# A fused convolution kernel: corner blending in PSUM, one bank for transposed corners, grouped offset rounds, one expert code per pixel

**Profiler page.** The page is one execution under the profiler, slowest core; times in us unless marked ns, Lnnn a source line. Parts: engine busy times, 40 slices in busy tenths (PEclk is TensorE's granted clock), DMA queues, the critical chain, the costliest instruction groups (busy, mean ns, idle before and its releaser), DMA issues. The chain is left out here.

```text
span 3569.3 us, 65877 instructions
## 1 busy us (share of the span) xinstructions
PE 3315.9 (93%) x19896; PEld 2625.6 (74%) x19896; DVE 2813.0 (79%) x7051; ACT 1727.8 (48%) x3249; POOL 2147.8 (60%) x2312
## 2 busy tenths in 40 slices
PE   6798898888999999999899999999999999999899
PEld 3466566656777777777778777677788878788788
DVE  3588878879787888879888778788898988888643
ACT  3455555555454545454445445455455545555310
POOL 0377777767565656565556555566667767777200
PEclk9899999999999999999999999999999999999999
DMA  7899999999789999899889989899899898989301
GB/s 255 284 374 352 342 329 346 370 386 369 266 304 336 315 318 327 306 347 332 290 305 334 310 301 312 293 312 331 298 339 342 321 336 300 343 312 342 136 30 44
DMA packets 338785, 1087.62 MB, mean 305 GB/s; under 512 B 36816, under 2 KB 91632, under 8 KB 338192
## 3 DMA queue, kind: packets, MB, share of 16 engines
q0 software_dynamic: 259200, 943.83, 73.8%
q1 hardware_dynamic: 79248, 139.86, 11.0%
HBM read 1000.23 MB, written 83.33 MB: 304 GB/s over the span
## 5 line engine op out<-in xcount | busy, mean ns | idle before, releaser
L839 DVE SCALAR_TENSOR_TENSOR corners<-corners,weight 128x256 f32<-128x256 f32 x5400 | 2239.7, 478 | 459.4 <-ACT corners L457 451.5
L429 POOL DMA_INDIRECT corners<-table,entry x1800 | 1991.1, 1106 | 1013.0 <-PE p_turn L614 546.2
L629 PE MATMUL p_acc<-val,wdef 128*128 128x256 f32 x7200 | 1736.0, 385 | 16.4 <-DVE x L851 15.7
L629 PEld LDWEIGHTS p_acc<-val,wdef 128*128 128x128 f32 x7200 | 1318.5, 193 | 165.3 <-DVE x L851 16.9
L457 ACT ACTIVATE corners<-corners,small,weight 128x256 f32<-128x256 f32 x1800 | 1008.8, 594 | 422.8 <-DMA corners<-table,entry 420.8
L466 ACT ACTIVATE val<-p_turn 128x512 f32<-128x512 f32 x900 | 533.8, 593 | 1126.6 <-PE p_turn L614 1091.5
L614 PE MATMUL p_turn<-idn,corners 128*128 128x128 f32 x3600 | 594.3, 283 | 155.9 <-DVE corners L839 137.2
L614 PEld LDWEIGHTS p_turn<-idn,corners 128*128 128x128 f32 x3600 | 423.4, 145 | 348.1 <-DVE corners L839 157.6
L743 PE MATMUL p_moe<-xm,wexp 128*128 128x256 f32 x1800 | 481.1, 390 | 0.0
L743 PEld LDWEIGHTS p_moe<-xm,wexp 128*128 128x128 f32 x1800 | 326.6, 190 | 105.1 <-issue 68.3
L643 PE MATMUL p_part<-strip,woff 128*32 128x256 f32 x3024 | 269.7, 402 | 8.7 <-ACT strip L482 8.7
(11 more groups left out here) (98 smaller groups left out, 1431.6 us busy)
## 6 DMA issues: line engine op xcount, KB each, us to landing
table<-turned SPq DMA_DIRECT2D x240, 224.0 KB
corners<-table,entry POOLq DMA_INDIRECT x1800, 6.1
xin<-x_in_dram SPq DMA_DIRECT2D x20, 1280.0 KB, 10.0
x<-x_in_dram SPq DMA_DIRECT2D x20, 1280.0 KB, 10.3
out_dram<-x SPq DMA_DIRECT2D x20, 1280.0 KB, 8.0
wdef<-w_deform_dram SPq DMA_DIRECT2D x1, 2304.0 KB, 9.4
table<-strip SPq DMA_DIRECT2D x8, 168.0 KB
wexp<-w_expert_dram SPq DMA_DIRECT2D x1, 1024.0 KB, 10.6
```

What stands on the lines that cost most here:

```text
L429: nc.gpsimd.indirect_dma_start(corners[:, local % RING, :], None, tables[step.sample][:, :], bass.IndirectOffsetOnAxis(ap=entry[j][:, t, k ...
L629: mm = nc.tensor.matmul(p_acc[j % 2][:, PIX * m:PIX * (m + 1)], wdef[:, HALVES * k + h, P * m:P * (m + 1)], val[:, l % 2, h, :], start=(k ...
L839: nc.vector.scalar_tensor_tensor(out=acc, in0=corners[:, unit, CH * c:CH * (c + 1)], scalar=weight[j][:, t, k, c:c + 1], in1=acc, op0=ALU. ...
```

**Starting point.**

| engine | busy us | share of the span |
|---|---|---|
| TensorE matmul (PE) | 3315.9 | 93% |
| TensorE weight load (PEld) | 2625.6 | 74% |
| VectorE (DVE) | 2813.0 | 79% |
| ScalarE (ACT) | 1727.8 | 48% |
| GpSimd (POOL) | 2147.8 | 60% |

**Computes.**

```python
x = x + deform_conv(gn(x), offsets=conv3x3(gn(x), w_off), w_deform)   # bilinear samples at 9 moved taps
x = x + moe(gn(x), Wr, We, Ws, top_k=1)

# deform_conv: val = sum of 4 corners, each weight * gather(corner); then
# einsum("bckhw,ock->bohw", val, w_deform)
# moe: per pixel t: gate = one-hot(argmax softmax(t @ Wr)); out = gate-chosen t @ We[e] + t @ Ws
# gn: group norm over 32 groups of channels, no affine part
```

**Change tried.** The sum of the corners is no longer kept in the gathered unit in SBUF. ScalarE writes the scaled first corner into one of two PSUM banks, `p_blend[l % 2]`, which holds both tiles of a pair; VectorE adds two corners there and writes the last sum back to the unit in SBUF. Its first addition waits for both tiles of the pair to be scaled, and a scaling waits until the pair that held its bank before has been blended. The transposed corners have one PSUM bank instead of two. The parts of the offsets and the transposed table share one bank, the five offset rounds of a patch stand in one row at fixed pairs, and so do the adding of the parts and the table's transpositions. In the routing the four-way mask becomes one code per pixel: the equality with the best score is left out, TensorE spreads two tiles of codes instead of six of masks, and VectorE compares and multiplies in one scalar_tensor_tensor per expert.

```diff
 PART_ROUNDS = -(-TAPS * HALVES // QUADS)
-CHUNK_FROM, CHUNK_SLOTS = 9, 5
-PART_SLOTS = PART_ROUNDS + 2
+PART_AT = [1, 12, 16, 21, 29]
+ADD_AT = [7, 16, 17, 25, 34]
+CHUNK_AT = [3, 9, 14, 19, 24, 31]
+BLENDS = 3 * TILES
 STAT_PIX = 320
...
-def chunk_beside(l):
-    c, rest = divmod(l - CHUNK_FROM, CHUNK_SLOTS)
-    return c if rest == 0 and 0 <= c < CHUNKS else None
+def beside(slots, l):
+    return slots.index(l) if l in slots else None
+def before(slots, l):
+    return sum(at < l for at in slots)
...
-        p_turn = [pb(f"p_turn{i}", [P, HALVES * PIX]) for i in range(2)]
+        p_turn = pb("p_turn", [P, HALVES * PIX])
+        p_blend = [pb(f"p_blend{i}", [P, TILES * CH]) for i in range(2)]
         p_acc = [pb(f"p_acc{i}", [P, HALVES * PIX]) for i in range(2)]
-        p_part = pb("p_part", [P, PIX + STRIP_TILES * OFFS])
-        p_offs = p_part[:, PIX:PIX + STRIP_TILES * OFFS]
-        p_table_bank = pb("p_table", [P, CHUNK * CH])
-        p_table = p_table_bank[:, :].rearrange("p (i c) -> p i c", i=CHUNK)
-        p_route = pb("p_route", [P, 512])
-        p_logits = p_route[:, 0:TILES * EXPERTS]
+        p_strip = pb("p_strip", [P, CHUNK * CH])
+        p_part = p_strip
+        p_table = p_strip[:, :].rearrange("p (i c) -> p i c", i=CHUNK)
+        p_small = pb("p_small", [P, 512])
+        p_logits = p_small[:, 0:TILES * EXPERTS]
+        p_code = p_small[:, P:2 * P]
+        p_offs = p_small[:, 2 * P:2 * P + STRIP_TILES * OFFS]
         p_moe = pb("p_moe", [P, HALVES * PIX])
...
             "tensor": [(conv_done, 1), (mask_done, 1), (moe_done, 1)],
-            "vector": [(x1_done, 1), (xm_ready, 1), (out_ready, 1), (prepped, 1)],
+            "vector": [(x1_done, 1), (xm_ready, 1), (out_ready, 1), (prepped, 1), (blended, 2 * BLENDS)],
         }
...
         table_banks = [p_table, p_moe[:, :].rearrange("p (i c) -> p i c", i=CHUNK)]
-        part_banks = [p_part, p_acc[0]]
-        offs_banks = [p_turn[n][:, 0:STRIP_TILES * OFFS] for n in range(2)]
-        def by_expert_mask(bank):
-            return bank.bitcast(BF16).rearrange("p (e n) -> p e n", e=EXPERTS - 1)
+        part_banks = [p_acc[1], p_acc[0]]
+        offs_banks = [p_turn[:, 0:STRIP_TILES * OFFS], p_offs]
+        def spread_code(bank):
+            return bank[:, 0:PIX // 2].bitcast(BF16)
...
             def scale_corner(q, l):
-                j, k = divmod(l % PAIRS, TAPS)
+                n = PAIRS * q + l
+                l, q = l % PAIRS, q + l // PAIRS
+                j, k = divmod(l, TAPS)
+                act.wait_ge(blended, BLENDS * (n + 1) if l else BLENDS * (n + 2))
                 for t in range(TILES):
-                    local = TILES * (l % PAIRS) + t
-                    act.wait_ge(gathered[local % RING], 16 * (UNITS // RING * (q + l // PAIRS) + local // RING + 1))
-                    c = corners[:, local % RING, 0:CH]
-                    nc.scalar.activation(c, c, ACT.Identity, bias=zero,
-                                         scale=weight[j][:, t, k, 0:1]).then_inc(scaled, 1)
+                    local = TILES * l + t
+                    act.wait_ge(gathered[local % RING], 16 * (UNITS // RING * q + local // RING + 1))
+                    nc.scalar.activation(p_blend[l % 2][:, CH * t:CH * (t + 1)], corners[:, local % RING, 0:CH],
+                                         ACT.Identity, bias=zero, scale=weight[j][:, t, k, 0:1]).then_inc(scaled, 1)
             def copy_val(q, l):
...
                 b = l % PAIRS % 2
-                nc.scalar.activation(val[:, b, :, :].rearrange("p h n -> p (h n)"), p_turn[b][:, :],
+                nc.scalar.activation(val[:, b, :, :].rearrange("p h n -> p (h n)"), p_turn[:, :],
                                      ACT.Copy).then_inc(val_ready, 1)
...
                             if not (last and step.last_sample and l + 1 >= PAIRS):
                                 copy_val(q, l + 1)
-                        if step.table is not None and chunk_beside(l - 1) is not None:
-                            copy_chunk(STRIPS * step.table + s, chunk_beside(l - 1), p_table)
-                        if step.table is not None and l < PART_SLOTS * COLS and l % PART_SLOTS == PART_ROUNDS:
-                            copy_part(COLS * (STRIPS * step.table + s) + l // PART_SLOTS, p_part, part[:, :])
+                        if step.table is not None and beside(CHUNK_AT, l - 1) is not None:
+                            copy_chunk(STRIPS * step.table + s, beside(CHUNK_AT, l - 1), p_table)
+                        if step.table is not None and beside(PART_AT, l - 1) is not None:
+                            copy_part(COLS * (STRIPS * step.table + s) + beside(PART_AT, l - 1), p_part, part[:, :])
                         if step.sample is not None and not (last and step.last_sample and l + 3 >= PAIRS):
                             scale_corner(STRIPS * step.sample + s, l + 3)
...
                 n = PAIRS * q + l
                 l = l % PAIRS
-                pe.wait_ge(val_ready, START + reuse(n, l))
+                pe.wait_ge(val_ready, START + n)
                 for t in range(TILES):
-                    pe.wait_ge(blended, 6 * n + 5 + t)
+                    pe.wait_ge(blended, BLENDS * (n + 2) + 5 + t)
                     unit = (TILES * l + t) % RING
                     for h in range(HALVES):
-                        mm = nc.tensor.transpose(p_turn[l % 2][:, PIX * h + P * t:PIX * h + P * (t + 1)],
+                        mm = nc.tensor.transpose(p_turn[:, PIX * h + P * t:PIX * h + P * (t + 1)],
                                                  corners[:, unit, P * h:P * (h + 1)], idn[:, :])
                     mm.then_inc(unit_free, 1)
...
                     mm.then_inc(offs_done, 1)
-            def offset_part(q, l):
-                j, i = divmod(l, PART_SLOTS)
-                g = COLS * q + j
-                if i == 0:
-                    pe.wait_ge(part_copied, START + g)
-                if i < PART_ROUNDS:
+            def offset_part(q, j, l):
+                pe.wait_ge(part_copied, START + COLS * q + j)
+                pe.wait_ge(table_copied, START + CHUNKS * q + before(CHUNK_AT, l))
+                for i in range(PART_ROUNDS):
                     part_round(j, i, strip, p_part)
-                elif i == PART_ROUNDS + 1:
-                    add_parts(g, j, part, p_offs)
             def turn_chunk(c, strip, bank):
...
-            def table_turn(q, c):
+            def table_turn(q, c, l):
                 pe.wait_ge(table_copied, START + CHUNKS * q + c)
+                pe.wait_ge(part_copied, START + COLS * q + before(PART_AT, l))
                 turn_chunk(c, strip, p_table)
...
-                masks = by_expert_mask(expert_buffers(final, j % COLS)[2])
+                spread = spread_code(expert_buffers(final, j % COLS)[2])
                 pe.wait_ge(routed, ROUTE * (g + 1))
-                for e in range(1, EXPERTS):
-                    for t in range(TILES):
-                        mm = nc.tensor.transpose(masks[:, e - 1, P * t:P * (t + 1)],
-                                                 mask[:, t, e:e + 1].to_broadcast([P, P]), idn_bf[:, :])
+                for t in range(TILES):
+                    mm = nc.tensor.transpose(spread[:, P * t:P * (t + 1)],
+                                             code[:, t:t + 1].to_broadcast([P, P]), idn_bf[:, :])
                 mm.then_inc(mask_done, 1)
...
                         if step.table is not None and j < COLS - 1:
                             q = STRIPS * step.table + s
-                            if chunk_beside(l) is not None:
-                                table_turn(q, chunk_beside(l))
-                            if l < PART_SLOTS * COLS:
-                                offset_part(q, l)
+                            if beside(CHUNK_AT, l) is not None:
+                                table_turn(q, beside(CHUNK_AT, l), l)
+                            if beside(ADD_AT, l) is not None:
+                                if step.expert is not None:
+                                    g = COLS * (STRIPS * step.expert + s) + j
+                                    pe.wait_ge(xm_ready, START + (EXPERTS - 1) * (g + 1))
+                                add_parts(COLS * q + beside(ADD_AT, l), beside(ADD_AT, l), part, p_offs)
+                            if beside(PART_AT, l) is not None:
+                                offset_part(q, beside(PART_AT, l), l)
                         if step.expert is not None:
                             expert_part(STRIPS * step.expert + s, j, k, last)
...
                         unit = (TILES * l + t) % RING
                         if c == 1:
-                            dve.wait_ge(scaled, TILES * n + t + 1)
+                            dve.wait_ge(scaled, TILES * (n + 1))
                         else:
-                            dve.wait_ge(blended, 6 * n + 2 * (c - 2) + t + 1)
-                        acc = corners[:, unit, 0:CH]
```

(30 more changed lines are left out.)

**Estimate beforehand.** TensorE was taken as the limit where sampling, table building and experts overlap (685 of 700 us busy), DMA in the first image's sampling. Rounds 33 + code 17 - waits 3 = 47 us of 3578.6, about 3531 us, range 3492 to 3575 us.

**Outcome.** The kernel now needs 3.7% less time.

The changed kernel takes 3441.19 us (median; 3440.15 to 3442.88) against 3574.68 us: a ratio of 0.9631, 95% interval 0.9604 to 0.9659. It is 133 us faster, nearly three times the 47 us of the forecast, and outside its range. The profiled execution took 3438.7 us.

What follows compares the result with a forecast made beforehand.

Steps and rivals of the forecast that it cites:

- about the same time for each operation: Blend's scaling and adding moved to PSUM: each operation expected to take about the same time as before.
- an add a fifth longer: Slower case: adding into PSUM lengthens VectorE's operations a fifth, 583 to 700 of 700 us; kernel about 3630 us; slower 0.10.
- The stage that was taken for DMA-bound: First image's sampling, without experts: DMA at 0.98, TensorE 149 of 180 us; work taken off TensorE buys little.
- The last image: Its sampling isn't bound by TensorE alone, so only 17 of the code's 22 us were counted.
- The grouped rounds: Five offset rounds in a row on TensorE: 0.9 us a patch, 46 us for two images, counted as 33 us.
- cut to 33 us: Rounds' 46 us reduced because a 2.4 us block makes other slots shorter than VectorE's share at times.
- a lone round: Between convolution and expert product on TensorE: 2.40 us with one round, 1.73 us without, so 0.67 us each.
- The code per pixel: Two mask transposes remain of six on TensorE: 0.22 us a patch, 17 of 22 us counted.
- The waits at strip ends: Wait for both scaled tiles, and scalings waiting for the blend before at 20 strip ends: about 3 us lost.

Runs made afterwards that it cites:

- the rounds alone: Kernel before with only the five offset rounds of a patch put in one row; separate banks, masks and sum in SBUF stay: 3520.11 us, 0.985 of before.
- the code alone: Kernel before with only the code per pixel in place of the masks, two spreading transposes for six: 3579.96 us, 1.0011 of before.

**Why the prediction was right in its direction and wrong in its size.**

**The main cause, missed: the sum in PSUM frees GpSimd.** The kernel was forecast at 3531 us and took 3441 us, 133 us less than before. With the corner sum alone put back into SBUF the changed kernel took 3524 us, so 83 of the 133 us hang on the place of the sum. The forecast had put it at "about the same time for each operation" less 3 us of waits. The first half was right: VectorE's add took 478 ns before and 474 to 482 ns after. The step that failed was to look at the price of the operation on its own engine only, and so to set this term to -3 us where it measured 83 us of gain. Adds with both tensor inputs in SBUF held up some of GpSimd's gathers: these took 1106 ns on the mean before and 940 ns after, and a held gather ended 0.81 us after one of VectorE's adds had ended, mostly the last of a row. With only the second input of the adds read from SBUF again, writes to PSUM and all waits kept, gathers took 1071 ns and the kernel 3515 us. So the input's place is the main cause, not the output's and not the scaling's. The other side that the forecast named, an add a fifth longer, did not arise; its price of 117 us had also been taken on all of VectorE's 583 us, though the adds are 2239.7 of its 2813.0 us.

The Trainium skill, SBUF — State Buffer, section "SBUF: two separate sides", says that VectorE and GpSimd share a pair of ports as an exclusive lock, which a VectorE operation with two SBUF inputs takes against a GpSimd operation that reads SBUF. A gather reads its row numbers (`entry`) from SBUF. The runs agree: adds of 474 to 487 ns either way, and a mean gather of 1071 ns with the second input in SBUF and 940 ns with it in PSUM.

**The stage that was taken for DMA-bound was not.** In a late stretch of the first image the DMA engines stood at a share of 0.98, and the forecast counted nothing there. That work taken off TensorE buys little in this image was right: the rounds alone and the code alone left it 2 and 5 us longer. But with the change the share was 1.00 in that stretch and the image 36 us shorter; over most of the image the rate rose from 357 to 375 GB/s. So the share near one had not meant that no more could be moved. What set the first image before was how fast GpSimd could start gathers: 18 turns of 1.138 + 0.30 us (a turn goes from the start of one gather to that of the next) and about 2 us of preparation make 28 us of the 29.2 us that a patch took on average (700.3 us for 24). After the change the same sum gives 24 of 27.8 us, and GpSimd waits for freed units instead (127 us between 200 and 850 us, where it had been 60 us between 200 and 880 us). With GpSimd's turn lengthened from 1.24 to 1.46 us by idle additions, and VectorE untouched, this image went from 668 to 710 us, past the 700 us of before. With the sum alone back in SBUF only 18 of the 36 us went again, which fits its mean gather of 1102 ns in this image, against 1138 before; why it was shorter is open.

**The last image.** The forecast said that TensorE alone does not bind it, which was right, but named no other limit. It gained 39 us. The same lengthened turn gave 18 of them back. That turn of 1.46 us was still a little shorter than the image's mean turn before (1.18 + 0.30 us); over 432 turns this makes some 9 us more, by estimate. The rest may go with the unevenness of the holds (30 of its 450 gathers had taken over 2 us); that is argued, not shown, for no run held single gathers for long while it kept the mean.

**The grouped rounds: right, and too small.** Forecast: 0.9 us a patch, 46 us in the two TensorE-bound images, cut to 33 us for fear that a block starves the other pairs. Put in a row alone, the rounds brought 52 us; by the profiles these two images gained 57 us, 1.1 us a patch. The cut was not needed. And a lone round cost more than the 0.67 us from convolution to expert product: from convolution to convolution it was 3.80 us with one (1512.42 to 1516.22 in the trace before) against 3.03 us without (2701.64 to 2704.67), 0.77 us. Five would cost 3.85 us, where a block costs its pair 5.58 - 3.03 = 2.55 us.

**The code per pixel: right in the row, nothing in the sum.** Forecast 17 us. Alone it measured 1.0011 of before (0.9995 to 1.0026). The transposes shrank from 0.50 to 0.28 us and ordinary patches by 0.2 to 0.3 us. In the stage after the last patch the forecast of 0.22 us for each of 25 patches, 5.5 us, fits: it took 220.6 us before, 214.7 us with the code alone and 214.6 us with the whole change. But the sampling of the images did not get shorter as a whole; in the second image two patches around strip ends got longer in the one profile. Why they did is open.

**The waits at strip ends.** Forecast: 3 us lost. In the trace after, ScalarE waits 32 us for blends before a scaling (27.7 + 4.3 us), but ScalarE is busy for only 49% of the span. VectorE's own wait for the scaling, now of both tiles, did not grow: 451.5 us before, 396.3 us after. What of these waits reached the end was not isolated.

**The sum.** 52 us (rounds) + 0 (code) + 83 us (place of the sum) = 135 us, against 133 us measured; the terms of the forecast were 33 + 17 - 3 us. That the parts add up so well is in part luck. Rounds and code were measured in the kernel before, the place of the sum in the changed one, and by image they don't add up: in the first image they make 11 us of the 36. The single bank of transposed corners and the new places of the other offset and table work were not run alone. The direction was forecast from TensorE's rows and held; most of the gain came from a term that had been set to a small loss.

**What to carry to other kernels.**

Before costing a move of an operand between SBUF and PSUM, look at which other engine the operation may hold up: here VectorE's time for an add hardly changed, and GpSimd's gathers got 15% shorter. Where GpSimd starts the DMAs, list the durations of the gathers, not only their median (942 ns before, with a longest of 5634 ns), and set their sum per stage against the stage's length; a DMA share near 1 doesn't show that the engines that start the transfers could not be faster. Small pieces of TensorE work that are strewn between others can cost more each than in a row (here 0.77 us against 2.55 / 5 = 0.51 us), so measure them from neighbour to neighbour.

**What the runs showed of the hardware that was not expected.**

- A held gather was held not for the rest of one add (0.48 us) but over a row of them: 3.66 us and the last seven adds of a row of twelve in the case shown, up to 5.63 us in the whole trace. Of the 81 gathers over 1.5 us, 77 ended 0.81 us behind the end of such a row. Where the next VectorE operation had an operand in PSUM, as in 34 of the 81, the gather went on beside it (in the case shown an operation of 0.68 us on a PSUM input began at 2699.47, the gather ended at 2700.37). By the section of the Trainium skill's page SBUF — State Buffer named above, the one that starts first has the ports for the whole instruction; the longest hold here outlasted eleven adds, and the measurement decides.
- Most gathers were not held: the median was 942 ns before and 937 ns after. 298 of the 1800 took over 1.15 us before, and none after. Even beside one and the same row of twelve adds one gather took 1.09 us and the next 3.66 us; what decides which is held is open.
- An operation of 0.20 us ahead of a gather lengthened the turn by 0.09 us only, because the gap of 0.30 us ahead of the gather shrank to 0.15 us; a second one added 0.13 us.
